# One message-passing layer on one core: the last quad of a turn tile by tile, its register loads in other quads, a last gather of 5 rows

## The chip, the cores and the metric

The kernel runs on one core of a Trainium2 chip. The metric is the device time of one execution in microseconds (us); lower is better. The profile is one execution recorded by the hardware profiler. Engines are named as in the profile: PE is the matrix engine (PEld its weight load), DVE the vector engine, ACT the scalar engine, POOL the engine that issues the gathers, SP the one that issues the other transfers. A "q" behind a name (DVEq, SPq) is that engine's instruction queue.

## The reference, cut to what matters

3,125 nodes with 128 features, 53,125 edges sorted by destination. The features of the source node of each edge are multiplied by weights computed from the edge's length encoding, and summed per destination.

```
h  = relu(layernorm(x))
y  = node_attr * (h @ W_l1)                      # a table of 3125 rows
w  = silu(edge_lengths @ W_fc1) @ W_fc2          # 4 x 32 weights per edge
ys = y[src]                                      # the gather
f  = concat(w1*ys0*ea0, w4*dot(ys1,ea1), w2*ys0*ea1, w3*ys1*ea0)
agg = segment_sum(f, dst)
out = x + c_s * node_attr * (h @ W_sc) + c_x * node_attr * (agg @ W_l2)
```

## The kernel before, in words

The edges are cut into tiles of 128 (one edge per partition), four tiles make a quad, eight quads (j = 0 to 7, one after the other in the code) make a turn, and 13 turns are run by a loop on every engine: 104 quads, 416 tiles. The edge list is padded from 53,125 to 53,248: the very last tile holds 5 edges and 123 padding rows whose index is 0.

The order on each engine is written out by hand, and engines meet through semaphores:

- **POOL** gathers the rows of y for one tile with one indirect DMA, L346, four per quad, into one of 8 slots of y_src. Quads 0 to 3 come out of x directly (L332), the other 100 out of the table in memory. Before a quad's four gathers, POOL waits until the indices of that quad were staged (idx_staged, counted up by ACT) and until the slot's earlier quad was used (y_free, counted up by DVE behind its products, L683).
- **ACT** does one silu for each quad (L419) and then copies four columns of indices to idx_now (stage, L367) for the quad seven places ahead; the copy waits until DVE has counted up y_free for the quad before.
- **DVE**, for quad j: loads the quad's window base from base_row into a register (L660), waits for the quad's weights and its gather, makes the products in three instructions over four tiles (L672, L675, L678), adds the window sums of the quad before into agg (L608), counts y_free up, and builds the four selection matrices of the next quad (L564, four instructions). In two quads of a turn it also stages and clears a finished chunk (L620, L627), and two quads on adds it to the output (L636). In quad 7 it loads two more registers, last_base and first (L664, L666), which only the code behind the loop uses.
- **PE**, for quad j: the second matmul of the weights of quad j+1 (L777), the first one of quad j+2 (L772), then the aggregation of quad j: four matmuls per half over the four tiles (L828 when the first half of the products is there, L832 when all are).
- Behind the loop PE runs one matmul without use (L842), DVE adds the last window sums (L608), stages two chunks, PE maps them, DVE adds them to the output (L636), and SP stores both together (L319).

The quad behind the last one does not exist, but its selection matrices and weights are still computed by the same code.

Of the kernel before, what the change touches and what calls it, by code (L numbers as in the profile page):

```python
# [64 lines left out]
WARM_END = 1  # L65
# [4 lines left out]
assert SLOTS_C == 2 * PAIRS and PAIRS > TURNS  # L70

# [33 lines left out]
def edge_conv_program(nc, x, consts, fc1_w, src_idx, dst_tiles, dst_quads,  # L105
# [7 lines left out]
    with ctx:  # L113
# [107 lines left out]
        gathered = [sem(f"gathered{j}") for j in range(SLOTS)]  # L221
# [52 lines left out]
        def _(sp):  # L274
# [41 lines left out]
            with nc.sync.Fori(0, PAIRS - first) as k:  # L316
                sp.wait_ge(flushed, (rounds * TURNS + k) * 2 + 4)
                c = last_pairs(first + k) * 2
                sp.dma_start(out_rows[:, bass.ds(c, 2), :],  # L319
                             out_sb[:, bass.ds(c, 2), :]).then_inc(s_out, 16)  # L320
                sp.wait_ge(s_out, stores * 16 + k * 16 + 16)
                sp.sem_inc(landed, 1)

        @block.gpsimd
        def _(pool):
# [32 lines left out]
            for j in range(BODY - EARLY):  # L358
                gather(j, rounds * QUADS + j)
# [84 lines left out]
        def _(dve):  # L444
# [198 lines left out]
            with nc.vector.Fori(0, rounds) as r:  # L643
# [10 lines left out]
                with nc.vector.Fori(0, TURNS) as b:  # L654
                    turn = r * TURNS + b
                    for j in range(BODY):
# [10 lines left out]
                        dve.wait_ge(fc2_done, step + 1)  # L667
                        dve.wait_ge(gathered[j], turn * (16 * TQ) + 16 * TQ)
                        w = w_ps[i][:, :].rearrange("p (t k u) -> p t k u", t=TQ, k=4)
                        y = y_src[:, j, :, 0:FEAT].rearrange("p t (k u) -> p t k u", k=4)  # L670
                        pr = prod[:, i, :, :, :].rearrange("p t a (k u) -> p t a k u", k=4)
                        nc.vector.tensor_tensor(  # L672
                            pr[:, :, :, 0, :], w[:, :, 0:2, :],
                            y[:, :, 0:1, :].to_broadcast([P, TQ, 2, MUL]), ALU.mult)
                        nc.vector.tensor_tensor(  # L675
                            pr[:, :, 0, 1:4, :], w[:, :, 2:3, :].to_broadcast([P, TQ, 3, MUL]),
                            y[:, :, 1:4, :], ALU.mult).then_inc(prod_a_done, 1)
                        nc.vector.tensor_tensor(  # L678
                            pr[:, :, 1, 1:4, :], w[:, :, 3:4, :].to_broadcast([P, TQ, 3, MUL]),
                            y[:, :, 1:4, :], ALU.mult).then_inc(prod_b_done, 1)  # L680
                        add_sums(base, 1 - i, step)
                        dve.wait_ge(prod_b_done, step + 1)
                        dve.sem_inc(y_free, 1)  # L683
# [20 lines left out]
        def _(pe):  # L704
# [110 lines left out]
            with nc.tensor.Fori(0, rounds) as r:  # L815
                with nc.tensor.Fori(0, TURNS) as b:
                    for j in range(BODY):
# [8 lines left out]
                        pe.wait_ge(prod_a_done, step + 1)  # L826
                        for t in range(TQ):
                            nc.tensor.matmul(agg_ps[i][:, 0:WIN], prod[:, i, t, 0, :], sel[:, i, t, 0, :],  # L828
# [101 lines left out]
```

## Time and profile before

| | |
|---|---|
| median of 3 runs | 545.52 us (543.83 to 546.67) |
| the profiled execution's own time | 542.75 us |
| its span in the trace | 540.6 us |
| mean granted PE clock | 0.968 of full speed |
| busy: PE, DVE, ACT, POOL | 458.9, 361.7, 109.3, 399.2 us |

The times in the rows below count from the start of the span, 540.6 us long; 2.15 us of the execution's own time lie around it. Busy time is time in which an engine executes; waiting and the issue of an instruction are not in it.

### The profile page before, as it was taken

The numbers are of one execution on the slowest core, as the hardware profiler recorded it, in microseconds if no ns is written. First come the engines' busy times: TensorE is split into PE (matmuls) and PEld (weight loads), VectorE is DVE, ScalarE is ACT, GpSimd is POOL, SyncE is SP. The second block draws the span as 40 slices with busy tenths as digits, with TensorE's granted clock in tenths as the row PEclk, the third lists the DMA queues.
The fourth block names the chain that finished last, engine by engine and source line by source line (L and its number), as shares of the span: only waits on it lengthen the run. The fifth ranks groups of instructions, "written<-read, shape, count | busy, mean of one in ns | idle before, by whom it ended". The sixth has DMA issues, their size and how long they took to land.

```text
span 540.6 us, 10831 instructions
## 1 busy us (share of the span) xinstructions
PE 458.9 (85%) x3141; PEld 378.8 (70%) x3141; DVE 361.7 (67%) x1042; ACT 109.3 (20%) x286; POOL 399.2 (74%) x424
## 2 busy tenths in 40 slices
PE   6887999999987878977897788889787888777986
PEld 5775888888866667766676666777666676666865
DVE  6887878787775575575566566566656665765764
ACT  6871112121111111111111111111111111111110
POOL 7776777777777777777777777777777777777770
PEclk9989999999999998899899999899999899999889
DMA  9881221222112122122212122122222222212221
GB/s 249 268 316 50 55 62 50 63 53 63 53 49 63 53 53 62 49 53 63 53 49 63 53 53 63 50 52 63 53 53 58 53 53 63 53 50 62 53 53 29
DMA packets 25245, 38.73 MB, mean 72 GB/s; under 512 B 7213, under 2 KB 17581, under 8 KB 24853
## 3 DMA queue, kind: packets, MB, share of 16 engines
q0 software_dynamic: 13312, 27.30, 19.3%
q1 hardware_dynamic: 11925, 11.34, 6.5%
q8 instruction: 3, 0.05, 0.0%
q14 instruction: 5, 0.04, 0.0%
HBM read 35.13 MB, written 3.47 MB: 71 GB/s over the span
## 4 chain that ended last, share of the span: by engine, by line
POOL 56%; issue 21%; PE 12%; DVE 5%; DMA 2%; DVEq 2%; POOLq 1%; SPq 0%
POOL y_src L346 53%; PE agg_ps L832 3%; POOL y_src L332 3%; PE fc_ps L772 2%; PE agg_ps L828 2%; PE w_ps L777 2%; DVE prod L675 1%; DVE sel L564 1%; DVE prod L678 1%; DMA y_src<-x_dram,idx_sb 1%; DVEq L660 1%; DMA y_src<-y_table,idx_now 1%; POOLq L343 1%; PE flush_ps L811 1%; PE win_ps L759 1%
## 5 line engine op out<-in xcount | busy, mean ns | idle before, releaser
L346 POOL DMA_INDIRECT y_src<-y_table,idx_now x400 | 378.7, 947 | 123.6 <-issue 121.4
L828 PEld LDWEIGHTS agg_ps<-sel,prod 128*128 128x128 f32 x832 | 103.2, 191 | 142.9 <-issue 142.8
L828 PE MATMUL agg_ps<-sel,prod 128*128 128x42 f32 x832 | 107.9, 280 | 68.5 <-DVE prod L675 68.1
L672 DVE TENSOR_TENSOR prod<-w_ps,y_src 128x256 f32<-128x256 f32 x104 | 44.2, 425 | 152.8 <-DMA y_src<-y_table,idx_now 128.7
L564 DVE SCALAR_TENSOR_TENSOR sel<-win_ps,dst_rel,ea_sb 128x168 f32<-128x168 f32 x416 | 134.4, 386 | 5.9
L419 ACT ACTIVATE h_sb<-fc_ps 128x512 f32<-128x512 f32 x105 | 62.8, 598 | 351.2 <-PE fc_ps L772 351.2
L832 PE MATMUL agg_ps<-sel,prod 128*128 128x126 f32 x832 | 121.3, 290 | 0.0
L777 PE MATMUL w_ps<-c_sb,h_sb 128*128 128x128 f32 x840 | 117.5, 285 | 2.0 <-DVE out_sb L589 2.0
L772 PE MATMUL fc_ps<-len_sb,fc_sb 128*128 (+1 forms) x212 | 110.0, 601 | 0.0
L777 PEld LDWEIGHTS w_ps<-c_sb,h_sb 128*128 128x128 f32 x840 | 107.3, 200 | 2.6 <-issue 2.4
L832 PEld LDWEIGHTS agg_ps<-sel,prod 128*128 128x128 f32 x832 | 103.7, 196 | 0.0
L678 DVE TENSOR_TENSOR prod<-w_ps,y_src 128x384 f32<-128x384 f32 x104 | 57.0, 548 | 0.0
L675 DVE TENSOR_TENSOR prod<-w_ps,y_src 128x384 f32<-128x384 f32 x104 | 57.0, 548 | 0.0
L608 DVE TENSOR_TENSOR agg<-agg,agg_ps 128x168 f32 x105 | 33.6, 320 | 0.2 <-PE agg_ps L832 0.2
L772 PEld LDWEIGHTS fc_ps<-len_sb,fc_sb 128*128 128x128 f32 x212 | 33.0, 196 | 0.0
L367 ACT COPY idx_now<-idx_sb 128x4 int32 (+1 forms) x107 | 20.3, 191 | 58.5 <-DVEq L683 58.0
L811 PE MATMUL flush_ps<-c_sb,stage_sb 128*128 128x64 f32 x162 | 24.1, 291 | 0.0
L811 PEld LDWEIGHTS flush_ps<-c_sb,stage_sb 128*128 128x128 f32 x162 | 23.5, 218 | 0.0
L332 POOL DMA_INDIRECT y_src<-x_dram,idx_sb x16 | 15.2, 952 | 4.9 <-issue 4.6
L627 DVE COPY agg<-blank 128x512 f32 x26 | 11.2, 429 | 3.8 <-DVE stage_sb L620 0.9
L620 DVE COPY stage_sb<-agg 128x512 f32 x28 | 12.3, 441 | 0.3 <-DVE agg L608 0.3
L806 PE MATMUL flush_ps<-c_sb,stage_sb 128*128 128x128 f32 x54 | 11.8, 305 | 0.5 <-DVE stage_sb L620 0.5
(92 smaller groups left out, 159.8 us busy)
## 6 DMA issues: line engine op xcount, KB each, us to landing
y_src<-y_table,idx_now POOLq DMA_INDIRECT x400, 2.5
len_sb<-lengths_dram SPq DMA_DIRECT2D x3, 1024.0 KB, 11.9
out_dram<-out_sb SPq DMA_DIRECT2D x14, 128.0 KB, 1.9
y_table<-xn SPq DMA_DIRECT2D x6, 256.0 KB
ea_sb<-edge_at_dram SPq DMA_DIRECT2D x1, 840.0 KB, 6.5
out_sb<-x_dram SPq DMA_DIRECT2D x1, 832.0 KB, 7.9
out_sb<-x_dram SPq DMA_DIRECT2D x1, 512.0 KB, 5.0
fc_sb<-fc_w_dram SPq DMA_DIRECT2D x1, 512.0 KB, 8.5
```

Source lines behind the costliest of these rows:

```text
L346: pool.indirect_dma_start(y_src[:, slot, t, 0:FEAT], None, y_table[:, :], bass.IndirectOffsetOnAxis(idx_now[:, slot, t:t + 1], 0),).then_i ...
L419: nc.scalar.activation(h_sb[:, i, :], fc1_ps[i][:, :], ACT.Silu, scale=C_FC1).then_inc(silu_done, 1)
L564: last = nc.vector.scalar_tensor_tensor(sel[:, i, t, :, :], places.unsqueeze(1).to_broadcast([P, NK, WIN]), dst_rel[:, bass.ds(col + t, 1) ...
L608: nc.vector.tensor_tensor(here, here, agg_ps[i][:, 0:NK * WIN].rearrange("p (k n) -> p k n", k=NK), ALU.add).then_inc(summed, 1)
L672: nc.vector.tensor_tensor(pr[:, :, :, 0, :], w[:, :, 0:2, :], y[:, :, 0:1, :].to_broadcast([P, TQ, 2, MUL]), ALU.mult)
L675: nc.vector.tensor_tensor(pr[:, :, 0, 1:4, :], w[:, :, 2:3, :].to_broadcast([P, TQ, 3, MUL]), y[:, :, 1:4, :], ALU.mult).then_inc(prod_a_d ...
L678: nc.vector.tensor_tensor(pr[:, :, 1, 1:4, :], w[:, :, 3:4, :].to_broadcast([P, TQ, 3, MUL]), y[:, :, 1:4, :], ALU.mult).then_inc(prod_b_d ...
L772: nc.tensor.matmul(fc1_ps[i][:, :], fc1_sb[:, group, :], len_sb[:, col], start=True, stop=True).then_inc(fc1_done, 1)
L777: last = nc.tensor.matmul(w_ps[i][:, t * P:(t + 1) * P], h_sb[:, i, t * P:(t + 1) * P], fc2_sb[:, :], start=True, stop=True)
L811: last = nc.tensor.matmul(cols, stage_sb[:, 1 + d, half, :], wd, start=False, stop=(d == 2))
L828: nc.tensor.matmul(agg_ps[i][:, 0:WIN], prod[:, i, t, 0, :], sel[:, i, t, 0, :], start=(t == 0), stop=(t == TQ - 1))
L832: last = nc.tensor.matmul(agg_ps[i][:, WIN:NK * WIN], prod[:, i, t, 1, :], sel[:, i, t, 1:NK, :].rearrange("p k n -> p (k n)"), start=(t = ...
```

## The change

Four edits:

- **Quad 7 by tiles.** Its four gathers raise four semaphores (tile_gathered) instead of one. DVE makes the products tile by tile, three small instructions each, as the tiles land, and adds the sums of quad 6 behind the second tile. PE aggregates tile by tile, and the first weight matmul of quad j+2 moves behind the aggregation.
- **Register loads.** Quad 7 loads no register: its own base is loaded in quad 5, last_base and first are loaded in quad 0.
- **The very last gather** has 5 rows instead of 128.
- **Behind the loop** the matmul without use is gone, and SP stores the two last chunks in two transfers, each as soon as its half is done.

The diff, cut to its core:

```
-WARM_END = 1
+LAST = EDGES - (TILES - 1) * P
...
             with nc.sync.Fori(0, PAIRS - first) as k:
-                sp.wait_ge(flushed, (rounds * TURNS + k) * 2 + 4)
                 c = last_pairs(first + k) * 2
-                sp.dma_start(out_rows[:, bass.ds(c, 2), :],
-                             out_sb[:, bass.ds(c, 2), :]).then_inc(s_out, 16)
+                for half in range(2):
+                    sp.wait_ge(flushed, (rounds * TURNS + k) * 2 + 3 + half)
+                    sp.dma_start(out_rows[:, bass.ds(c + half, 1), :],
+                                 out_sb[:, bass.ds(c + half, 1), :]).then_inc(s_out, 16)
...
-            def gather(j, step):
+            def gather(j, step, rows=P):
...
+                    n = rows if t == TQ - 1 else P
                     pool.indirect_dma_start(
-                        y_src[:, slot, t, 0:FEAT], None, y_table[:, :],
-                        bass.IndirectOffsetOnAxis(idx_now[:, slot, t:t + 1], 0),
-                    ).then_inc(gathered[slot], 16)
+                        y_src[0:n, slot, t, 0:FEAT], None, y_table[:, :],
+                        bass.IndirectOffsetOnAxis(idx_now[0:n, slot, t:t + 1], 0),
+                    ).then_inc(gathered[slot] if slot < SLOTS - 1 else tile_gathered[t], 16)
...
-                        base = nc.vector.value_load(base_row[0:1, bass.ds(quad, 1)],
-                                                    min_val=0, max_val=SLOTS_C * P - WIN)
-                        if j == BODY - 1:
+                        if j < BODY - 1:
+                            base = nc.vector.value_load(base_row[0:1, bass.ds(quad, 1)],
+                                                        min_val=0, max_val=SLOTS_C * P - WIN)
+                        else:
+                            base = next_base
+                        if j == BODY - 3:
+                            next_base = nc.vector.value_load(base_row[0:1, bass.ds(quad + 2, 1)],
+                                                             min_val=0, max_val=SLOTS_C * P - WIN)
+                        if j == 0:
                             last_base = nc.vector.value_load(base_row[0:1, QUADS:QUADS + 1],
...
+                            dve.wait_ge(fc2_done, step + 1)
+                            for t in range(TQ):
+                                dve.wait_ge(tile_gathered[t], turn * 16 + 16)
...
+                                nc.vector.tensor_tensor(
+                                    pr[:, :, 0, :], w[:, 0:2, :], y[:, 0:1, :].to_broadcast([P, 2, MUL]), ALU.mult)
+                                first_half = nc.vector.tensor_tensor(
+                                    pr[:, 0, 1:4, :], w[:, 2:3, :].to_broadcast([P, 3, MUL]), y[:, 1:4, :], ALU.mult)
+                                second_half = nc.vector.tensor_tensor(
+                                    pr[:, 1, 1:4, :], w[:, 3:4, :].to_broadcast([P, 3, MUL]), y[:, 1:4, :], ALU.mult)
+                                if t < TQ - 1:
+                                    second_half.then_inc(tile_done, 1)
+                                if t == 1:
+                                    add_sums(base, 1 - i, step)
...
-                        fc1(bass.ds((b + (j + 2) // BODY) * QE, QE), (j + 2) % BODY, i)
+                        if j < BODY - 1:
+                            fc1(bass.ds((b + (j + 2) // BODY) * QE, QE), (j + 2) % BODY, i)
...
+                            for t in range(TQ):
+                                if t < TQ - 1:
+                                    pe.wait_ge(tile_done, turn * (TQ - 1) + t + 1)
+                                else:
+                                    pe.wait_ge(prod_b_done, step + 1)
+                                nc.tensor.matmul(agg_ps[i][:, 0:WIN], prod[:, i, t, 0, :], sel[:, i, t, 0, :],
+                                                 start=(t == 0), stop=(t == TQ - 1), skip_group_check=True)
...
-            for _ in range(WARM_END):
-                last = nc.tensor.matmul(w_ps[1][:, :], ones[:, :], h_t[:, 0:4, :].rearrange("p c f -> p (c f)"),
-                                        start=True, stop=True)
```

How instructions stand on DVE at the entry of a turn, quad 0, before (TENSOR_LOAD loads a register):

```order
L654 UNCONDITIONAL_BRANCH [waits moved]
L654 ISA
L660 TENSOR_LOAD base_row
L660 ISA x2
L667 ISA
L668 ISA [waits fc2_done]
L672 TENSOR_TENSOR prod<-w_ps,y_src 128x8x32 [waits gathered0]
```

The same place in the changed kernel:

```order
L659 UNCONDITIONAL_BRANCH [waits moved]
L659 ISA
L666 TENSOR_LOAD base_row
L666 ISA x2
L675 TENSOR_LOAD base_row
L675 ISA x2
L677 TENSOR_LOAD again
L677 ISA x2
L679 ISA
L680 ISA [waits fc2_done]
L684 TENSOR_TENSOR prod<-w_ps,y_src 128x8x32 [waits gathered0]
```

Two loads with the small instructions behind them now stand ahead of the first product of every turn. Next DVE in quad 7, before, from the quad's register loads to the first selection matrix of the next quad:

```order
L660 TENSOR_LOAD base_row
L660 ISA x2
L664 TENSOR_LOAD base_row
L664 ISA x2
L666 TENSOR_LOAD again
L666 ISA x2
L672 TENSOR_TENSOR prod<-w_ps,y_src 128x8x32 [waits gathered7,fc2_done]
L675 TENSOR_TENSOR prod<-w_ps,y_src 128x4x96
L678 TENSOR_TENSOR prod<-w_ps,y_src 128x4x96
L608 TENSOR_TENSOR agg<-agg,agg_ps 128x4x42
L564 ISA [waits prod_b_done]
L564 SCALAR_TENSOR_TENSOR sel<-win_ps,dst_rel,ea_sb 128x168
```

The same place in the changed kernel, from the second tile on:

```order
L704 TENSOR_TENSOR prod<-w_ps,y_src 128x2x32 [waits tile_gathered1]
L706 TENSOR_TENSOR prod<-w_ps,y_src 128x96
L708 TENSOR_TENSOR prod<-w_ps,y_src 128x96
L613 ISA [waits summed,agg_done]
L613 TENSOR_TENSOR agg<-agg,agg_ps 128x4x42
L704 TENSOR_TENSOR prod<-w_ps,y_src 128x2x32 [waits tile_gathered2]
L704 TENSOR_TENSOR prod<-w_ps,y_src 128x2x32 [waits tile_gathered3]
L706 TENSOR_TENSOR prod<-w_ps,y_src 128x96
L708 TENSOR_TENSOR prod<-w_ps,y_src 128x96
L569 ISA [waits prod_b_done]
L569 SCALAR_TENSOR_TENSOR sel<-win_ps,dst_rel,ea_sb 128x168
```

The loads are gone from quad 7, the addition of the sums stands between the second and the third tile, and the selection matrices still follow the last product.

## Rows read from the trace of the kernel before

**Rows 1.** Costliest groups: instructions with count, busy us, mean ns, idle before, releaser.

```profile
L346 POOL DMA_INDIRECT y_src<-y_table,idx_now x400 | 378.7, 947 | 123.6 <-issue 121.4
...
L672 DVE TENSOR_TENSOR prod<-w_ps,y_src 128x256 f32<-128x256 f32 x104 | 44.2, 425 | 152.8 <-DMA y_src<-y_table,idx_now 128.7
...
L419 ACT ACTIVATE h_sb<-fc_ps 128x512 f32<-128x512 f32 x105 | 62.8, 598 | 351.2 <-PE fc_ps L772 351.2
```

**Rows 2.** Waits of POOL from 50 to 527 us: total us, times, longest.

```profile
POOL y_src L346 <- issue: 115.5, 379, 0.3
POOL y_src L346 <- DVEq L683: 0.6, 2, 0.3
POOL y_src L346 <- ACT idx_now L367: 0.3, 1, 0.3
```

**Rows 3.** Timeline, entry of the first turn: start, length, engine, line.

```profile
43.84 0.13 DVE L648 COPY base_row<-base_row 1x1 int32<-1x1 int32 x1
...
45.55 0.42 DVE L672 TENSOR_TENSOR prod<-w_ps,y_src 128x256 f32<-128x256 f32 x1 [1.26 <-PE w_ps L777]
45.81 0.94 POOL L346 DMA_INDIRECT y_src<-y_table,idx_now  x1 [0.30 <-issue]
...
46.35 0.55 DVE L678 TENSOR_TENSOR prod<-w_ps,y_src 128x384 f32<-128x384 f32 x1
...
47.09 0.19 ACT L367 COPY idx_now<-idx_sb 128x4 int32 x1 [0.96 <-DVEq L683]
...
48.09 0.94 POOL L346 DMA_INDIRECT y_src<-y_table,idx_now  x1 [1.33 <-ACT idx_now L367]
```

**Rows 4.** Chain of waits from 70 to 74 us, quad 7: start, length, what.

```profile
71.11 0.32 DVEq L664
...
71.74 0.31 DVEq L666
...
72.53 0.13 DVE prod L672
```

**Rows 5.** Timeline of the last two quads and the end.

```profile
522.39 0.94 POOL L346 DMA_INDIRECT y_src<-y_table,idx_now  x1 [0.30 <-issue]
...
524.98 0.42 DVE L672 TENSOR_TENSOR prod<-w_ps,y_src 128x256 f32<-128x256 f32 x1 [1.94 <-DMA y_src<-y_table,idx_now]
...
527.38 0.94 POOL L346 DMA_INDIRECT y_src<-y_table,idx_now  x1 [0.30 <-issue]
...
527.84 0.34 DVE L636 SCALAR_TENSOR_TENSOR out_sb<-flush_ps,c_sb,out_sb 128x128 f32 x1
...
530.97 0.42 DVE L672 TENSOR_TENSOR prod<-w_ps,y_src 128x256 f32<-128x256 f32 x1 [2.79 <-DMA y_src<-y_table,idx_now]
531.31 0.55 DVE L675 TENSOR_TENSOR prod<-w_ps,y_src 128x384 f32<-128x384 f32 x1
531.77 0.55 DVE L678 TENSOR_TENSOR prod<-w_ps,y_src 128x384 f32<-128x384 f32 x1
...
532.00 1.06 PE L828 MATMUL agg_ps<-sel,prod 128*128 128x42 f32 x8 [1.02 <-DVE prod L675]
532.24 0.32 DVE L608 TENSOR_TENSOR agg<-agg,agg_ps 128x168 f32 x1
532.63 1.29 DVE L564 SCALAR_TENSOR_TENSOR sel<-win_ps,dst_rel,ea_sb 128x168 f32<-128x168 f32 x4
...
534.16 0.33 DVE L608 TENSOR_TENSOR agg<-agg,agg_ps 128x168 f32 x1 [0.25 <-PE agg_ps L832]
```

**Rows 6.** The gathers L346 from 500 us on: issue to landing.

```profile
DMA to landing us min/median/max: 2.5/2.5/3.5
```

**Rows 7.** Timeline: three mapping matmuls, a slow stretch, then the end.

```profile
523.49 1.38 PE L811 MATMUL flush_ps<-c_sb,stage_sb 128*128 128x64 f32 x6
...
535.72 0.78 PE L811 MATMUL flush_ps<-c_sb,stage_sb 128*128 128x64 f32 x6
```

**Rows 8.** DMA view, 515 to 541 us: GB/s in 40 slices of 0.65 us.

```profile
GB/s 101 0 101 0 101 0 101 0 101 0 101 25 76 32 69 44 57 82 19 88 13 38 142 80 43 0 0 0 0 0 0 0 0 0 0 0 0 202 0 0
```

More of the change, by code:

```diff
@@ L220, in edge_conv_program @@
         quads_begun = sem("quads_begun")
-        gathered = [sem(f"gathered{j}") for j in range(SLOTS)]
+        gathered = [sem(f"gathered{j}") for j in range(SLOTS - 1)]
+        tile_gathered = [sem(f"tile_gathered{t}") for t in range(TQ)]
+        tile_done = sem("tile_done")
         fc1_done = sem("fc1_done")
@@ L358, in _ @@
             for j in range(BODY - EARLY):
-                gather(j, rounds * QUADS + j)
+                gather(j, rounds * QUADS + j, P if j < BODY - EARLY - 1 else LAST)
         @block.scalar
@@ L672, in _ @@
[L672 to L680, printed above, removed]
@@ L822, in _ @@
                         fc2((j + 1) % 2)
-                        fc1(bass.ds((b + (j + 2) // BODY) * QE, QE), (j + 2) % BODY, i)
+                        if j < BODY - 1:
+                            fc1(bass.ds((b + (j + 2) // BODY) * QE, QE), (j + 2) % BODY, i)
                         pe.wait_ge(sel_done, step + 1)
-                        pe.wait_ge(prod_a_done, step + 1)
-                        for t in range(TQ):
-                            nc.tensor.matmul(agg_ps[i][:, 0:WIN], prod[:, i, t, 0, :], sel[:, i, t, 0, :],
-                                             start=(t == 0), stop=(t == TQ - 1))
@@ L830, in _ @@
-                        pe.wait_ge(prod_b_done, step + 1)
-                        for t in range(TQ):
-                            last = nc.tensor.matmul(agg_ps[i][:, WIN:NK * WIN], prod[:, i, t, 1, :],
-                                                    sel[:, i, t, 1:NK, :].rearrange("p k n -> p (k n)"),
-                                                    start=(t == 0), stop=(t == TQ - 1))
+                        if j < BODY - 1:
+                            pe.wait_ge(prod_a_done, step + 1)
+                            for t in range(TQ):
+                                nc.tensor.matmul(agg_ps[i][:, 0:WIN], prod[:, i, t, 0, :], sel[:, i, t, 0, :],
+                                                 start=(t == 0), stop=(t == TQ - 1))
+                            pe.wait_ge(prod_b_done, step + 1)
+                            for t in range(TQ):
+                                last = nc.tensor.matmul(agg_ps[i][:, WIN:NK * WIN], prod[:, i, t, 1, :],
+                                                        sel[:, i, t, 1:NK, :].rearrange("p k n -> p (k n)"),
+                                                        start=(t == 0), stop=(t == TQ - 1))
+                        else:
+                            turn = r * TURNS + b
+                            for t in range(TQ):
+                                if t < TQ - 1:
+                                    pe.wait_ge(tile_done, turn * (TQ - 1) + t + 1)
+                                else:
+                                    pe.wait_ge(prod_b_done, step + 1)
+                                nc.tensor.matmul(agg_ps[i][:, 0:WIN], prod[:, i, t, 0, :], sel[:, i, t, 0, :],
+                                                 start=(t == 0), stop=(t == TQ - 1), skip_group_check=True)
+                                last = nc.tensor.matmul(agg_ps[i][:, WIN:NK * WIN], prod[:, i, t, 1, :],
+                                                        sel[:, i, t, 1:NK, :].rearrange("p k n -> p (k n)"),
+                                                        start=False, stop=(t == TQ - 1), skip_group_check=True)
@@ L835, in _ @@
                         last.then_inc(agg_done, 1)
+                        if j == BODY - 1:
+                            fc1(bass.ds((b + (j + 2) // BODY) * QE, QE), (j + 2) % BODY, i)
                         for k, at in enumerate(FLUSH_AT):
@@ L839, in _ @@
                                 linear(k, n, flush_ps, n + 1)
-            for _ in range(WARM_END):
-                last = nc.tensor.matmul(w_ps[1][:, :], ones[:, :], h_t[:, 0:4, :].rearrange("p c f -> p (c f)"),
-                                        start=True, stop=True)
-            last.then_inc(s_warm, 1)
             with nc.tensor.Fori(0, PAIRS - first) as k:
```

35 lines of the change are left out of this document (26 added, 9 removed).

## The prediction, made before the changed kernel ran

> **What bounds the kernel now.** I read first the costliest groups [rows 1]. POOL's 400 gathers are busy 947 ns each and stand behind 0.30 us of "issue" each (121.4 us over some 400), so one gather costs 1.25 us and 400 cost 500 us of a span of 540.6 us. The DVE row says the same from the other side: before its first product DVE idles 152.8 us in all, 128.7 of it for the gather. Then I asked who holds POOL up [rows 2]. From 50 to 527 us nothing does: its waits are the plain issue gap, and the three others are no longer than that gap. So POOL, once it is past 50 us, runs at its own pace to the last gather, and whatever DVE, PE or ACT do in the turns is hidden as long as they do not hold a slot for several quads. Two places are left where work off POOL counts: what happens before 50 us, and what follows the last gather.
>
> Before 50 us there is one real wait [rows 3]. The gather at 45.81 ends at 46.75; the next starts at 48.09, after 1.33 us instead of 0.30, so 1.03 us are lost. It belongs to quad 8, whose indices ACT may stage only when DVE has used quad 0. The chain reads: DVE's third product of quad 0 starts at 46.35 and ends at 46.90, ACT copies the indices at 47.09, POOL starts at 48.09. Everything that delays quad 0 on DVE delays POOL by as much, and POOL never makes it up.
>
> After the last gather [rows 5]: it starts at 527.38, DVE starts the products at 530.97, PE the aggregation at 532.00, the last sums are added at 534.16, and from there the end is a chain of staging, mapping, adding and storing.
>
> **The change part by part.**
>
> *Loads in quad 0.* Two register loads now stand ahead of quad 0's first product. In quad 7 of the first turn, where nothing else held DVE, the second of those loads starts 0.63 us after the first (71.11, 71.74), and the product starts 0.79 us after that [rows 4]; quad 0 pays that tail already. So 2 x 0.63 = 1.26 us. Bounds: 0, if the queue had them done under the instruction ahead, and 2 x 0.79 = 1.58. I take 1.26, since in the first turn the loads can only start when the base row has been written, and quad 0's product waits for nothing else: its weights and its gather are early. POOL's wait grows from 1.03 to 2.29 us, the stream from the 17th gather on is 1.26 us late, and the last gather starts at 528.64. **Cost +1.26.** In the 12 other turns the two loads stand in the time in which DVE waits for its gather (128.7 us over all 104 quads, 1.24 us a quad on the mean [rows 1]); a late product there holds a slot that POOL wants only eight quads later. Without that cover each would cost 1.26 us a turn.
>
> *Load in quad 5, no load in quad 7.* The same cover hides the 0.63 us in quad 5. In the last quad the loads taken out stood in the wait from 528.18 (end of L636) to 530.97, so taking them out brings nothing by itself, but it lets DVE begin with the first tile at once.
>
> *Products by tile.* The three instructions over four tiles start 0.34 and 0.46 us apart and last 0.42, 0.55 and 0.55 us for 256, 384 and 384 elements [rows 5]. Between 256 and 384 the spacing grows by 0.12 and the length by 0.123, so by lines through these two points 64 elements take a spacing of 0.16 and 96 take 0.19; the full lengths are 0.24 and 0.27. A tile is then 0.16 + 0.19 + 0.19 = 0.54 us, the last one 0.62 to its end. These sizes are outside the rows, so bounds: three times the shortest DVE row, 0.13 [rows 3], gives 0.39 a tile; no overlap at all gives 0.78. I take 0.54, as every pair of products in the rows overlaps by about 0.09. In the first 12 turns the extra time, 4 x 0.54 against 0.34 + 0.46 + 0.46, lies under POOL as above.
>
> *PE in quad 7.* The moved weight matmul and its silu (598 ns [rows 1]) now follow the aggregation, so the weights of quad j+2 come later once a turn. POOL has eight slots in hand and DVE needs these weights a quad later; nothing on the path. Without the cover it would be the silu plus the matmul behind it, about 1 us a turn.
>
> *Last gather.* All gathers at the end land 2.5 us after their start, the very last 3.5 [rows 6]. It is the one with 123 equal indices, and I take it that those cost the 1.0. With 5 rows I let it land at 2.5, usable by DVE at 2.59 as for the quad before (522.39 to 524.98 [rows 5]): 528.64 + 2.59 = 531.23. Bounds: 3.59 (nothing gained), and 0.94 less if POOL's own time went with the rows. The Trainium skill, in "DMA: Bandwidth & Descriptors", section "Anatomy of one DMA — SWDGE (gpsimd) path", puts a DMA at a fixed 2.0 us plus bytes over 436 GB/s; by that 64 KB are an estimated 0.15 us and 5 rows would save no more than that. The rows do not bear it out for this gather, since equal bytes took 2.5 and 3.5.
>
> *The last quad put together.* DVE ends quad 102 with L636, before at 527.84 + 0.34 = 528.18, now 1.26 later at 529.44. Tiles 0 and 1 have landed (two and three gathers before the last). Tile 0 to 529.98, tile 1 to 530.52, the sums of quad 102 0.39 (532.24 to 532.63 before) to 530.91, tile 2 to 531.45, tile 3 to 532.07. The last landing, 531.23, is earlier than tile 3's turn, so **DVE and no longer the gather is late**. PE needs only one tile behind that, a quarter of its 16 passes: before, they ran from 532.00 to shortly ahead of 534.16, some 2.0 us, so 0.5; with the 0.14 from a product's end to PE's start (531.86 to 532.00) it is ready by 532.7. But DVE does not add the sums then: ahead of it stand the four selection matrices of a quad that does not exist. They start 0.31 behind the end of the last product (531.77 + 0.55 = 532.32 to 532.63), at 532.38, last 1.29, to 533.67, and the addition follows 0.24 later at the most (533.92 to 534.16), at 533.91. Before it was 534.16: **-0.25**. The 1.5 us that PE saves are mostly covered by those matrices, which before ran beside PE.
>
> *Store.* The first chunk's store goes out 0.8 us ahead, the second at the same place in the chain with half the bytes. All bytes of the old store move within one 0.65 us slice [rows 8], so half of them save at most about 0.3; bounds 0 and -0.6. **-0.2.**
>
> *The matmul without use* ran beside DVE's L608; the moved weight matmul takes its place.
>
> **Sum:** -0.25 - 0.2 = -0.45 us, with the 1.26 inside the first term. For the profiled execution, 542.75 (2.15 around the span), that is 542.3. The median shown is 545.52, 2.8 above that execution, so the forecast is 545.52 - 0.45 = **545.1 us**; its own range by tile price and landing is 544.3 to 546.0.
>
> **The rivals.**
>
> 1. *The loads do not reach POOL.* If they run under something, the stream is not late and L636 ends at 528.18. Then tile 3 could start at 530.19, after its landing at 529.97, and the addition comes at 532.65: -1.51 - 0.2 = -1.7, **543.8**. For it: a register load is queue work. Against: quad 0's own load lies open in the 1.26 us before the product [rows 3].
> 2. *Small products do not overlap* (slower). Each takes its full length, 0.78 a tile, between L636 and the last addition: 4 x 0.24 = +0.96, sum +0.5, **546.0**. It decides from 0.65 us a tile on, where the 0.45 are gone. Against it is the overlap of every pair before.
> 3. *The last landing stays long*, as by the page's fixed cost (above): 528.64 + 3.59 - 0.15 = 532.08 against tile 3's 531.45, +0.6, **545.7**. Against it the 2.5 of all other gathers.
> 4. *A slow stretch of PE falls on the end.* One ended shortly before: six mapping matmuls took 1.38 us there and 0.78 at the end [rows 7]. For two chunks, with the two wider matmuls of each, some 1.7 us at the worst, 0.8 for half of it: **546.2**.
> 5. *The gain of the tiles shows in full*, if the matrices did not stand in the way: the addition at about 532.8 instead of 533.91, a further -1.1, **544.0**. Against it: the order on DVE has them ahead of the addition.
>
> **How the numbers follow.** Forecast 0.50; rival 1 0.17, rival 2 0.12, rival 3 0.07, rival 4 0.07, rival 5 0.04, something unnamed 0.03. About 0.5%, 2.7 us, is what a measurement of this kernel can tell from no change: the three runs alone spread over 2.8 us. No case above comes to 2.7 us. So 0.09 for faster, nearly all out of rivals 1 and 5 with a low median; 0.06 for slower out of rivals 2 and 4; 0.85 for the same. The range takes in 543.8 and 546.2 and half a microsecond of spread on each side: 543.3 to 546.7.
>
> **What would show it.** In the profile after: POOL's wait in front of quad 8 at about 2.3 instead of 1.03 us over the gap, and the last gather's start near 528.6 (rival 1: near 527.4); spacing of the tile products 0.16 to 0.19; the last landing 2.5 or less; the last addition of sums directly behind the selection matrices, near 533.9, with PE done a microsecond earlier. The prediction is wrong if POOL waits on DVE or ACT in the turns after 50 us, which would say that the slots do not cover the longer quad 7, or if the stream of gathers itself changes its pace.

## The result, and the profile after

The changed kernel takes 541.64 us in the median of 10 runs (540.06 to 543.78); the kernel before, on the same chip, 543.91 us (543.46 to 546.70, 10 runs). The ratio is 0.9943, with a 95% interval of 0.9924 to 0.9962: 3.1 us faster, give or take 1.0, which is how the means lie (541.63 and 544.69); the medians lie 2.3 us apart. Forecast were 0.45 us, with 0.85 on no measurable change.

The profiled execution took 540.46 us, its span 538.5, 2.1 us less than the span before. Cut at two events the difference is:

| | before | after | |
|---|---|---|---|
| span start to last gather's start | 527.38 | 527.43 | +0.05 |
| last gather's start to the last addition of sums | 6.78 | 5.03 | -1.75 |
| that addition to the end of the span | 6.44 | 6.04 | -0.40 |

The bound has not moved. In the costliest groups of the changed kernel, POOL's gathers keep count, length and issue gap [rows 1]:

```profile
L351 POOL DMA_INDIRECT y_src<-y_table,idx_now x400 | 379.1, 948 | 123.3 <-issue 117.6
...
L684 DVE TENSOR_TENSOR prod<-w_ps,y_src 128x256 f32<-128x256 f32 x91 | 38.7, 425 | 139.5 <-DMA y_src<-y_table,idx_now 115.1
```

POOL's waits from 50 to 527 us (total us, times, longest) have the same three lines as before [rows 2], none longer than the gap of 0.3: the slower quad 7 and PE's later weights hold no gather.

```profile
POOL y_src L351 <- issue: 112.7, 370, 0.3
POOL y_src L351 <- ACT idx_now L372: 2.7, 9, 0.3
POOL y_src L351 <- DVEq L695: 0.6, 2, 0.3
```

At the entry of the first turn the chain of waits (start, length, what) shows the two moved loads where they were put, L675 and L677, the first 0.64 us behind quad 0's own load, the second 0.62 us behind the first, all ahead of the first product:

```profile
42.11 0.33 DVEq L666
...
42.75 0.30 DVEq L675
...
43.37 0.30 DVEq L677
...
44.28 0.13 DVE prod L684
```

But POOL does not wait for that product. The timeline of the same kernel has the first gather from the table, ACT's copy of the indices of quad 8, the gather in front of quad 8:

```profile
27.64 0.98 POOL L351 DMA_INDIRECT y_src<-y_table,idx_now  x1 [1.72 <-DMA y_table<-xn]
...
45.83 0.19 ACT L372 COPY idx_now<-idx_sb 128x4 int32 x1 [2.12 <-DVEq L695]
...
47.63 0.94 POOL L351 DMA_INDIRECT y_src<-y_table,idx_now  x1 [0.30 <-issue]
```

The gather in front of quad 8 started 1.80 us after ACT's copy, behind the plain gap; before it started 1.00 after the copy, and that copy was what it waited for [rows 3]. Two things differ from the execution profiled before: the stream of gathers itself began later (27.64 against 26.63, since the table's rows landed later), and DVE reached quad 0 earlier in spite of the loads (44.28 against 45.55).

The end of the changed kernel in its timeline, from the last gather on:

```profile
527.43 0.88 POOL L351 DMA_INDIRECT y_src<-y_table,idx_now  x1 [0.30 <-issue]
...
527.79 0.34 DVE L641 SCALAR_TENSOR_TENSOR out_sb<-flush_ps,c_sb,out_sb 128x128 f32 x1
...
528.05 0.21 DVE L704 TENSOR_TENSOR prod<-w_ps,y_src 128x64 f32<-128x64 f32 x1
528.18 0.25 DVE L706 TENSOR_TENSOR prod<-w_ps,y_src 128x96 f32<-128x96 f32 x1
...
528.34 0.25 DVE L708 TENSOR_TENSOR prod<-w_ps,y_src 128x96 f32<-128x96 f32 x1
...
528.50 0.21 DVE L704 TENSOR_TENSOR prod<-w_ps,y_src 128x64 f32<-128x64 f32 x1
...
529.69 0.33 DVE L613 TENSOR_TENSOR agg<-agg,agg_ps 128x168 f32 x1 [0.64 <-PE agg_ps L868]
...
530.40 0.21 DVE L704 TENSOR_TENSOR prod<-w_ps,y_src 128x64 f32<-128x64 f32 x1
...
531.25 1.29 DVE L569 SCALAR_TENSOR_TENSOR sel<-win_ps,dst_rel,ea_sb 128x168 f32<-128x168 f32 x4 [0.31 <-DVE prod L708]
...
532.46 0.32 DVE L613 TENSOR_TENSOR agg<-agg,agg_ps 128x168 f32 x1
```

The order is the predicted one: two tiles, the sums of quad 102, two tiles, the selection matrices, the last sums. A tile takes 0.45 us (528.05 to 528.50). The fourth tile (530.40) does not wait for its gather. The one wait in it, 0.64 us ahead of the sums of quad 102, is for PE, whose granted clock was half speed, its level of 1.2 GHz, some five microseconds earlier. The windows show it (time, busy us of PE, PEld, DVE, ACT, POOL, then the clock):

```profile
522.00:523.00 1.00, 1.00 (x6) 1.00 (x6) 0.94 (x5) 0.17 (x1) 0.69 (x2) 0.52 0.21 53
523.00:524.00 1.00, 1.00 (x6) 1.00 (x6) 0.37 (x2) 0.00 (x0) 0.69 (x2) 0.50 0.05 12
```

Nine of the profiles below and here have quad 7 by tiles and the gather of 5 rows. In four of them (this one, e6, e10, e11) the clock stood at half speed somewhere between 522 and 528 us, and these four take 5.03 to 5.05 us from the last gather to the last sums; the five others, at full clock there, take 4.25 to 4.36. Both profiles of the changed kernel itself, this one and e10, are among the four.

The gathers L351 from 500 us on, which before took up to 3.5 us from issue to landing [rows 6]:

```profile
DMA to landing us min/median/max: 2.0/2.2/2.5
```

### The profile page after: what moved, and what is told of

Its sections match the earlier page's. It is cut to its first block, busy times and chain, and to the rows that moved or that the text cites. A ratio compares the mean times of both kernels' runs of the same rounds, so it can differ in the third digit from the quotient of the medians.

```text
span 538.5 us, 10974 instructions
## 1 busy us (share of the span) xinstructions
PE 458.0 (85%) x3139; PEld 377.1 (70%) x3139; DVE 368.4 (68%) x1159; ACT 108.3 (20%) x286; POOL 399.7 (74%) x424
## 4 chain that ended last, share of the span: by engine, by line
POOL 40%; PE 26%; issue 17%; DVE 8%; DVEq 3%; DMA 3%; POOLq 1%; ACT 1%; ACTq 0%
POOL y_src L351 37%; PE agg_ps L868 6%; PE w_ps L811 5%; PE agg_ps L864 5%; PE fc_ps L806 5%; POOL y_src L336 3%; DMA y_src<-y_table,idx_now 2%; DVE prod L687 2%; PE flush_ps L845 2%; PE agg_ps L881 2%; DVE sel L569 1%; DVEq L666 1%; DVE prod L690 1%; PE agg_ps L879 1%; DVE agg L632 1%
## 5 line engine op out<-in xcount | busy, mean ns | idle before, releaser
L351 POOL DMA_INDIRECT y_src<-y_table,idx_now x400 | 379.1, 948 | 123.3 <-issue 117.6
L864 PEld LDWEIGHTS agg_ps<-sel,prod 128*128 128x128 f32 x728 | 91.1, 193 | 124.8 <-issue 124.6
L864 PE MATMUL agg_ps<-sel,prod 128*128 128x42 f32 x728 | 95.3, 282 | 60.3 <-DVE prod L687 59.8
L684 DVE TENSOR_TENSOR prod<-w_ps,y_src 128x256 f32<-128x256 f32 x91 | 38.7, 425 | 139.5 <-DMA y_src<-y_table,idx_now 115.1
L811 PE MATMUL w_ps<-c_sb,h_sb 128*128 128x128 f32 x840 | 116.2, 282 | 10.2 <-ACT h_sb L424 8.2
L811 PEld LDWEIGHTS w_ps<-c_sb,h_sb 128*128 128x128 f32 x840 | 104.8, 196 | 20.8 <-ACT h_sb L424 18.2
L868 PE MATMUL agg_ps<-sel,prod 128*128 128x126 f32 x728 | 107.6, 293 | 0.0
L868 PEld LDWEIGHTS agg_ps<-sel,prod 128*128 128x128 f32 x728 | 92.2, 198 | 0.0
L690 DVE TENSOR_TENSOR prod<-w_ps,y_src 128x384 f32<-128x384 f32 x91 | 49.9, 548 | 0.0
L687 DVE TENSOR_TENSOR prod<-w_ps,y_src 128x384 f32<-128x384 f32 x91 | 49.8, 548 | 0.0
L881 PE MATMUL agg_ps<-sel,prod 128*128 128x126 f32 x104 | 23.7, 314 | 0.0
L879 PE MATMUL agg_ps<-sel,prod 128*128 128x42 f32 x104 | 17.4, 251 | 0.1
L879 PEld LDWEIGHTS agg_ps<-sel,prod 128*128 128x128 f32 x104 | 15.7, 191 | 1.5 <-DVE prod L708 1.2
```

What stands on the lines that cost most here:

```text
L351: pool.indirect_dma_start(y_src[0:n, slot, t, 0:FEAT], None, y_table[:, :], bass.IndirectOffsetOnAxis(idx_now[0:n, slot, t:t + 1], 0),).th ...
L684: nc.vector.tensor_tensor(pr[:, :, :, 0, :], w[:, :, 0:2, :], y[:, :, 0:1, :].to_broadcast([P, TQ, 2, MUL]), ALU.mult)
L687: nc.vector.tensor_tensor(pr[:, :, 0, 1:4, :], w[:, :, 2:3, :].to_broadcast([P, TQ, 3, MUL]), y[:, :, 1:4, :], ALU.mult).then_inc(prod_a_d ...
L690: nc.vector.tensor_tensor(pr[:, :, 1, 1:4, :], w[:, :, 3:4, :].to_broadcast([P, TQ, 3, MUL]), y[:, :, 1:4, :], ALU.mult).then_inc(prod_b_d ...
L811: last = nc.tensor.matmul(w_ps[i][:, t * P:(t + 1) * P], h_sb[:, i, t * P:(t + 1) * P], fc2_sb[:, :], start=True, stop=True)
L868: last = nc.tensor.matmul(agg_ps[i][:, WIN:NK * WIN], prod[:, i, t, 1, :], sel[:, i, t, 1:NK, :].rearrange("p k n -> p (k n)"), start=(t = ...
```

## The experiments

The theory after the result: the loads cost on DVE what was forecast, but POOL often comes to quad 8 later than DVE lets it, so that they cost the kernel little; the rest is a tail that is shorter than forecast. The rival: the loads cost 1.26 us in every execution, and the tail gained that much more. Three chips were used; each ratio is against the kernel before on the same chip, whose median was 545.72 (first four), 544.04 (next four) and 545.47 us (last four).

**1. The loads alone, in the kernel before** (e1).

```
-                        if j == BODY - 1:
+                        if j == 0:
```

> The kernel before with one edit: the loads of last_base and first stand in quad 0 instead of quad 7. Theory A (the prediction's step: two loads delay quad 0's products by 1.26 us, and the gather stream with them): 1.26 us slower than before, ratio 1.002, and in the profile the gather in front of quad 8 starts 0.8 us behind ACT's copy with a wait of some 2.3 us over the plain gap. Theory B (that gather has slack over quad 0 in most executions, because the prologue's transfers land at varying times): ratio 1.000, no wait there or one under 1 us, although quad 0's first product stands 1.26 us later behind the base row. Either way the last quad's register loads are gone from the wait for the last gather, which gives nothing.

546.21 us, ratio 1.0006 (0.9986 to 1.0025). In its profile the stream began at 29.12, the copy of quad 8's indices came at 46.84, and the gather at 49.20 behind the plain gap: POOL did not wait for quad 0. One quad later it did wait, for ACT's copy of the indices of quad 9 (timeline):

```profile
54.02 0.18 ACT L367 COPY idx_now<-idx_sb 128x4 int32 x1
...
55.02 0.94 POOL L346 DMA_INDIRECT y_src<-y_table,idx_now  x1 [1.13 <-ACT idx_now L367]
```

That is 1.13 - 0.30 = 0.83 us over the gap, which the kernel before does not have there. So the loads cost nothing in front of quad 8 in that execution, and up to 0.83 in front of quad 9. The interval alone does not exclude 1.26 us.

**2. The changed kernel with these loads in quad 3** (e2).

```
-                        if j == 0:
+                        if j == 3:
```

> The changed kernel with one edit: the two loads stand in quad 3 instead of quad 0. Theory A: 1.26 us faster than the changed kernel, ratio to before near 0.992. Theory B: the same as the changed kernel, ratio to before 0.994, at the most 0.5 us from the executions in which quad 0 does hold the gather of quad 8.

542.40 us, ratio 0.9939 (0.9917 to 0.9962), beside 0.9943 of the changed kernel: 0.2 us by the ratios and not 1.26, though two intervals of 1 us to either side cannot tell these apart. Its end, where PE ran at full speed, is the undisturbed tail (timeline):

```profile
529.53 0.89 POOL L351 DMA_INDIRECT y_src<-y_table,idx_now  x1 [0.30 <-issue]
...
529.95 0.34 DVE L641 SCALAR_TENSOR_TENSOR out_sb<-flush_ps,c_sb,out_sb 128x128 f32 x1
...
530.21 0.21 DVE L704 TENSOR_TENSOR prod<-w_ps,y_src 128x64 f32<-128x64 f32 x1
...
530.67 0.21 DVE L704 TENSOR_TENSOR prod<-w_ps,y_src 128x64 f32<-128x64 f32 x1
...
531.13 0.32 DVE L613 TENSOR_TENSOR agg<-agg,agg_ps 128x168 f32 x1
531.37 0.22 DVE L704 TENSOR_TENSOR prod<-w_ps,y_src 128x64 f32<-128x64 f32 x1
...
531.83 0.21 DVE L704 TENSOR_TENSOR prod<-w_ps,y_src 128x64 f32<-128x64 f32 x1
...
532.13 0.25 DVE L708 TENSOR_TENSOR prod<-w_ps,y_src 128x96 f32<-128x96 f32 x1
532.68 1.29 DVE L569 SCALAR_TENSOR_TENSOR sel<-win_ps,dst_rel,ea_sb 128x168 f32<-128x168 f32 x4 [0.31 <-DVE prod L708]
...
533.89 0.32 DVE L613 TENSOR_TENSOR agg<-agg,agg_ps 128x168 f32 x1
```

From the last gather to the last sums 4.36 us, against 6.78 before. Here, too, the fourth tile waits for nothing.

**3. The 5-row gather alone, in the kernel before** (e3).

```
-                gather(j, rounds * QUADS + j)
+                gather(j, rounds * QUADS + j, P if j < BODY - EARLY - 1 else EDGES - (TILES - 1) * P)
```

> The kernel before with one edit: the very last gather has 5 rows. In the kernel before DVE waits for that gather, so what it saves shows in full. Theory A (the prediction took 1.0 us, the last landing falling from 3.5 to the usual 2.5): ratio 0.998, DVE's last products start about 2.6 us after the last gather instead of 3.6. Rival (5 rows save no more than the movement of 64 KB): 0.15 us, ratio 1.000. If the 5 rows also land sooner than a full gather, as the 2.0 us at the least in the changed kernel's profile hints, 1.5 us, ratio 0.997.

543.78 us, ratio 0.9958 (0.9936 to 0.9980). In its timeline the products start 2.40 us after the last gather, not 3.59 as before [rows 5], and the sums come 5.60 after it:

```profile
530.01 0.88 POOL L346 DMA_INDIRECT y_src<-y_table,idx_now  x1 [0.30 <-issue]
...
532.41 0.42 DVE L672 TENSOR_TENSOR prod<-w_ps,y_src 128x256 f32<-128x256 f32 x1 [1.51 <-DMA y_src<-y_table,idx_now]
...
535.61 0.33 DVE L608 TENSOR_TENSOR agg<-agg,agg_ps 128x168 f32 x1 [0.24 <-PE agg_ps L832]
```

6.78 - 5.60 = 1.18 us from the landing alone, near the 1.0 of Theory A. The time gained by the ratio, 2.3 us, is about twice that, which this profile does not explain; the interval reaches down to 1.1.

**4. The changed kernel with a last gather of 128 rows** (e4).

```
-                gather(j, rounds * QUADS + j, P if j < BODY - EARLY - 1 else LAST)
+                gather(j, rounds * QUADS + j, P)
```

> The changed kernel with one edit undone: the last gather has 128 rows again. The prediction had DVE's tile 3 begin behind tile 2 and not behind the landing, with 0.2 us to spare; a landing 1.0 us later then costs 0.6 to 0.8 us against the changed kernel, ratio to before 0.9955. If DVE's own order sets the end by more than that, the cost is 0; if the end hangs on the landing alone, 1.0 to 1.5 us.

545.40 us, ratio 0.9990 (0.9966 to 1.0013): the gain is gone within the interval. Against experiment 2 on the same chip that is 2.3 us (1.1 to 3.6, by the means of the runs), well over the 0.6 to 0.8 expected. Its timeline:

```profile
528.21 0.95 POOL L351 DMA_INDIRECT y_src<-y_table,idx_now  x1 [0.30 <-issue]
...
531.74 0.23 DVE L704 TENSOR_TENSOR prod<-w_ps,y_src 128x64 f32<-128x64 f32 x1 [1.17 <-DMA y_src<-y_table,idx_now]
...
533.81 0.32 DVE L613 TENSOR_TENSOR agg<-agg,agg_ps 128x168 f32 x1
...
535.56 1.38 PE L845 MATMUL flush_ps<-c_sb,stage_sb 128*128 128x64 f32 x6
```

Now the fourth tile waits 1.17 us for its gather and the sums come after 5.60 us: tiles without the shorter landing are worth 1.18 as well. With both, 2.42 (experiment 2): the two add up. This profile also shows the mapping at half speed (1.38 us against 0.78 before [rows 7]); that is not in the 5.60. From the last sums to the end it takes 7.79 us, against 6.03 to 6.16 in the eight other profiles with stores by halves. So in this execution the later landing costs 1.24 us of tail and the slow end 1.7 more. The matmul without use, which before ran behind the loop, is gone here; no run puts it back, so whether it would have kept PE at full clock is not known.

**5. Four more loads in quad 0 of the changed kernel** (e5), which are of no use.

```
+                            for _ in range(4):
+                                nc.vector.value_load(again[0:1, 0:1], min_val=FIRST_PAIR, max_val=TURNS)
```

> The changed kernel with four more register loads in quad 0, 2.52 us more ahead of its first product. Theory A (each load there delays the gather stream): 2.5 us slower than the changed kernel, ratio to before 0.999. Theory B (the gather of quad 8 has slack, of 0.8 us in the changed kernel's profile, 0.5 in that with the loads in quad 3, and only what goes beyond it is paid): a wait in front of quad 8 of some 1.7 us, between 0.5 and 2.5 by when the stream started in that execution, that gather 1.0 us behind the start of ACT's copy, and 1 to 2 us slower, ratio 0.996 to 0.998. If quad 0 holds nothing at all: no wait, ratio 0.994.

543.53 us, ratio 0.9990 (0.9978 to 1.0002): 0.0047 above the changed kernel's ratio, 2.6 us for four loads of 0.63 = 2.5. The two ratios come from two chips; against experiment 7, on the same chip and with two loads in quad 0 and held lengths, it is 2.1 us, give or take 0.9. In the profile the stream began at 28.47, the copy came at 49.08, and POOL waited 1.61 us over the gap, as Theory B had it, but then 1.32 us more in front of quad 9. So the time came out as by Theory A, the wait in front of quad 8 as by Theory B. Loads do reach POOL once DVE is late enough, at quad 8 and again at quad 9.

**6 and 7. The three large loads of edge lengths held until the table's stores have landed**, with the register loads in quad 3 (e6) and in quad 0 (e7). On SP, ahead of those loads:

```
+            sp.wait_ge(s_table, 16 * len(GROUPS))
```

> The changed kernel with the two loads in quad 3, and SP sends the three large loads of edge lengths only when all stores of the table have landed. In the profiles so far the first gather out of the table starts between 26.6 and 30.2 us, waiting for those stores, which share the transfer engines with 3 MB of lengths. Theory B: the stream starts near 26.6 every time, quad 8's gather then waits for quad 0 (up to 1.0 us, as in the profile before), and 0.5 to 1.5 us are gained over the changed kernel: ratio 0.992. Rival (the stores are late for another reason, or the lengths then come too late for PE's loop): stream start as before, ratio 0.994 or more.

> The same delay of the lengths, with the two loads left in quad 0 as in the changed kernel. With an early stream the slack is gone, so here the loads should cost what the prediction said: quad 8's gather waits 1.26 us longer than with the loads in quad 3, some 1.3 to 2.3 us, and the ratio is 0.002 above that one, near 0.9945. Rival (the loads cost nothing even then): the same wait and ratio as with the loads in quad 3.

540.11 us, 0.9925 (0.9907 to 0.9943), and 541.30 us, 0.9946 (0.9929 to 0.9962). Between the two, on one chip, lie 1.2 us (0.2 to 2.3, by the means), which is what the expectation had for the loads in quad 0. The profiles do not show it that way: POOL waited 1.05 us in front of quad 8 and nothing in front of quad 9 in e6, 0.39 and 0.42 in e7. The stream began at 26.79 in e6's profile and at 29.00 in e7's, so holding the loads does not by itself make the table land early.

**8. The padding rows with 123 different indices, in the kernel before** (e8).

```
-    src_p = padded(src, E)
+    src_p = np.concatenate([src, np.arange(E - EDGES, dtype=src.dtype)])
```

> The kernel before with one edit in the input: the 123 padding rows of the last tile have 123 different indices instead of 0; the gather keeps its 128 rows. If the equal indices make the last landing long, it falls from 3.5 to the usual 2.5 us, and DVE's last products start about 2.6 us behind the last gather: 1.0 us faster, ratio 0.998. If it is long because it is the last, or because a store runs beside it, 3.5 us and ratio 1.000.

542.54 us, ratio 0.9964 (0.9948 to 0.9980). The gathers from 500 us on, issue to landing:

```profile
DMA to landing us min/median/max: 2.4/2.5/2.5
```

The landing of 3.5 us is gone with as many rows and bytes as before; the sums come 5.72 us after the last gather (533.81 - 528.09). So the equal indices were the 1.0 us, and the 5 rows add 5.72 - 5.60 = 0.12. Here, too, the time gained by the ratio, 2.0 us (1.1 to 2.8), is more than the 6.78 - 5.72 = 1.06 of the tail.

**9. The two last chunks stored at once, in the changed kernel** (e9): the lines of SP as they were before.

> The changed kernel with the two last chunks stored in one transfer, as before. If the halves are worth what the profiles show from the last addition of sums to the end of the span (6.44 to 6.50 before, 6.04 to 6.11 with halves): 0.3 to 0.4 us above the changed kernel, and 6.4 to 6.5 in its profile. As predicted: 0.2. If the halves bring nothing: 0, and 6.04 to 6.11.

543.30 us, ratio 0.9961 (0.9941 to 0.9981). From the last sums to the end 6.35 us, 0.2 to 0.3 above the 6.03 to 6.16 of halves. The changed kernel beside it (experiment 10) is 1.5 us faster by the medians, 1.3 (0.3 to 2.4) by the means. In the two profiles the difference lies at the entry and not at the store: the last gather starts at 530.54 in e9 and at 528.51 in e10. What the other executions did is not known. In the profile of experiment 3, with one store as well, that store took longer (issue to landing):

```profile
DMA to landing us min/median/max: 2.4/2.4/2.4
```

It was 2.3 in e8, and 1.8 in e9 and before; halves took 1.5 to 1.9 (e5, e10, e11). So halves save about 0.3 in one execution and up to 0.9 in another.

By chance e9's profile is also the case for which the forecast was made: an early stream and a late DVE. Its timeline:

```profile
26.83 0.95 POOL L350 DMA_INDIRECT y_src<-y_table,idx_now  x1 [0.79 <-issue]
...
42.84 0.94 POOL L350 DMA_INDIRECT y_src<-y_table,idx_now  x1 [1.31 <-ACT idx_now L371]
...
47.56 0.42 DVE L683 TENSOR_TENSOR prod<-w_ps,y_src 128x256 f32<-128x256 f32 x1 [2.49 <-issue]
...
49.10 0.19 ACT L371 COPY idx_now<-idx_sb 128x4 int32 x1 [2.20 <-DVEq L694]
50.10 0.94 POOL L350 DMA_INDIRECT y_src<-y_table,idx_now  x1 [2.57 <-ACT idx_now L371]
```

POOL waits 2.57 - 0.31 = 2.26 us in front of quad 8; forecast were 2.29. That the two are so close is luck: DVE's product came 0.75 us later than forecast (47.56 for 46.81), and the stream had lost about as much, mostly by a wait in front of quad 7 (42.84) of 1.31 - 0.30 = 1.01 us that was 0.35 before.

**10, 11 and 12. The changed kernel, e2 and e6 once more, on one chip.**

> The changed kernel once more, to stand on the same chip as the three others. Theory A (the loads of quad 0 are paid only in executions in which the stream of gathers starts early): ratio to before 0.994 to 0.9955, and within 0.4 us of the kernel that has the loads in quad 3. Rival B (the loads are paid in full in every execution): the kernel with the loads in quad 3 is faster than this one by 1.26 us.

> The changed kernel with last_base and first loaded in quad 3. Theory A: 0 to 0.4 us below the changed kernel beside it. Rival B: 1.26 us below it.

> Loads in quad 3 and, on SP, the three large loads of edge lengths held until the table's stores have landed. Theory A: POOL waits ahead of the stream for the table's stores, and what SP moves beside them makes them late; the stream starts earlier in more executions: 0.6 to 1.5 us below the kernel with the loads in quad 3 alone. Rival: the stores land when they land whatever SP moves, and the earlier gain was chance: within 0.4 us of it.

541.80 us, 0.9943 (0.9918 to 0.9967); 541.72 us, 0.9936 (0.9904 to 0.9967); 541.35 us, 0.9919 (0.9889 to 0.9950). Loads in quad 0 against quad 3: 0.08 us by the medians, 0.4 by the ratios, 0.4 by the means with 1.1 to either side, which does not exclude 1.26. Three pairs on one chip each put a time on the loads in quad 0: experiment 1 against the kernel before 0.2 us (give or take 0.9), 10 against 11 0.4 (1.1), 7 against 6 1.2 (1.1). Weighted by their scatter they give an estimate of 0.6 us, give or take 0.5: neither nothing nor, most likely, 1.26 in every execution. The held length loads bring 0.4 us by the medians of 12 against 11, 0.9 by the ratios; no interval tells it from nothing. The version of experiments 6 and 12 has the lowest ratio on both chips, and beats the kernel before; that it beats the changed kernel is not shown.

What varies at the entry was then read from all profiles. POOL's gather in front of quad 8 starts 20.0 us after the first gather from the table, or 1.0 us after ACT's copy, whichever is later (within 0.25 us in all 14). Both times vary. The stream began between 26.6 and 30.2 us, in eleven profiles held by the landing of the table's stores; in the three others (before, e4, e9) the row names only the issue. DVE's time follows PE: at full clock DVE's product of quad 0, less its moved loads, starts at 43.0 to 44.2 us (8 profiles), and at 45.5 to 46.7 in the 6 where PE fell to half speed around 33 us. Two of those profiles in a window (columns as above), first e9, then e11:

```profile
33.00:34.00 1.00, 1.00 (x6) 1.00 (x6) 1.00 (x4) 1.00 (x5) 0.91 (x1) 0.50 1.03 402
```

```profile
33.00:34.00 1.00, 1.00 (x7) 0.76 (x6) 1.00 (x5) 1.00 (x5) 0.70 (x2) 1.00 1.00 406
```

How long PE idled just ahead of that stretch does not tell the cases apart: 1.23 us in e9 and 0.98 in e2, at half speed after it; 1.24 in the changed kernel and 0.98 in e11, at full speed after it.

The second wait, in front of quad 9, stands in five profiles (e1, e4, e5, e7, e9), and all five have loads in quad 0. In these five ACT's copy for quad 9 came 5.4 to 7.2 us after its copy for quad 8, where it mostly came after 3.8; PE ran at half speed for some microseconds between 43 and 54 us, and ACT's silu, which stands ahead of the copy, waited for PE. In e11 and e12 the copy was as late (6.1 and 6.2 us) with the loads in quad 3, and POOL did not wait. So the wait seems to take both, a slow PE and a late quad 0; no run parts them.

| profile | stream begins | PE clock, 32 to 34 us | product of quad 0 | wait over the gap at quad 8 | at quad 9 | last gather to last sums |
|---|---|---|---|---|---|---|
| before | 26.63 | 0.50 | 45.55 | 1.03 | 0 | 6.78 |
| changed | 27.64 | 1.00 | 44.28 | 0 | 0 | 5.03 |
| e1 | 29.12 | 1.00 | 45.30 | 0 | 0.83 | 6.79 |
| e2 | 28.46 | 0.50 | 45.53 | 0 | 0 | 4.36 |
| e3 | 30.15 | 0.50 from 33 on | 46.73 | 0 | 0 | 5.60 |
| e4 | 26.84 | 1.00 | 44.85 | 0.45 | 0.42 | 5.60 |
| e5, six loads | 28.47 | 1.00 | 47.53 | 1.61 | 1.32 | 4.32 |
| e6 | 26.79 | 0.50 | 45.63 | 1.05 | 0 | 5.04 |
| e7 | 29.00 | 0.50 | 47.06 | 0.39 | 0.42 | 4.25 |
| e8 | 29.03 | 1.00 | 43.96 | 0 | 0 | 5.72 |
| e9 | 26.83 | 0.50 in 33 to 34 | 47.56 | 2.26 | 0.43 | 4.31 |
| e10 | 28.64 | 1.00 | 45.35 | 0 | 0 | 5.03 |
| e11 | 28.45 | 1.00 | 43.91 | 0 | 0 | 5.05 |
| e12 | 28.78 | 1.00 | 44.18 | 0 | 0 | 4.34 |

Of the six profiles with two loads in quad 0 (changed, e1, e4, e7, e9, e10), taking 1.26 us off the product's start would have given POOL 0, 0, 0.45, 0.39, 1.26 and 0 in front of quad 8: 0.35 us on the mean. If the waits in front of quad 9 had gone with it, it would have given 0, 0.83, 0.87, 0.81, 1.26 and 0: 0.63. Both are estimates from six executions of five kernels.

## Why the prediction was wrong

**What bounds the kernel: right** past 50 us, but for the wait in front of quad 9, between 52 and 57 us, in five of the profiles. A wait of POOL after 50 us was one of the prediction's own signs of being wrong; it is not in the changed kernel's two profiles.

**"Everything that delays quad 0 on DVE delays POOL by as much, and POOL never makes it up": the step that failed.** The loads' price on DVE was right (42.75, 43.37, 0.63 each), that they lie open was right, and in the one execution with both conditions the wait was 2.26 for the forecast 2.29, by luck so closely. But that wait was read from one execution [rows 3] and taken for a property of the kernel. It holds only where the stream begins early or PE slows DVE; elsewhere POOL comes to quad 8 later than DVE, and two loads are hidden there. So +1.26 becomes +0.35 to +0.63 by the profiles, about +0.6 by the times. Rival 1, that the loads do not reach POOL, came nearer, for another reason than its own: they do not run under something on DVE, POOL is late for itself. Its 1.03 us before were part of the same chance.

**The tail: right in order, 0.91 us too long where PE ran at full clock, 0.24 where it came late (5.03).** Forecast from the last gather to the last sums were 533.91 - 528.64 = 5.27 us, measured 4.36 (e2). The differences are small and all of one sign: the first tile starts 0.26 after L641 does, not at its end (-0.12 with L641 itself, 0.42 after the gather for 0.46); each tile takes 0.46 and not 0.54 (four times -0.08); the sums between the tiles take 0.24 of DVE's time and not 0.39 (-0.15); the addition starts 1.21 us after the matrices and not 1.53 (-0.32), since it overlaps their end as the small instructions overlap one another. A tile's 0.46 lies halfway between the 0.54 taken and the lower bound of 0.39. The 0.24 behind the matrices was in the rows a wait for PE [rows 5] and went away with it. Rival 2, no overlap, is refuted: three products start 0.13 and 0.16 apart and are 0.21 and 0.25 long.

**Landing: right.** That equal indices made the 3.5 us is shown by experiment 8, that the landing would then be hidden by experiments 2 and 4. The Trainium skill, in "DMA: Bandwidth & Descriptors", section "Anatomy of one DMA — SWDGE (gpsimd) path", has the time of a DMA as a fixed part plus its bytes, by which equal bytes land alike. The traces do not agree for this gather: the same 128 rows' worth of bytes landed after 3.5 us with equal indices and after 2.5 with different ones. Rival 3, that the last landing stays long, falls with the 2.40 us of experiment 3.

**"The gain of the tiles shows in full": no.** The matrices stand ahead of the last sums and cover PE, as forecast.

**Store: -0.2 was small**: by the profiles about 0.3 where one store lands in 1.8 us and up to 0.9 where it takes 2.4.

**PE's slow stretches: right as a risk.** In four of nine profiles one cost about 0.7 us of the tail (5.03 against 4.36), and in e4 one fell on the mapping and cost 1.7.

Put together: -0.45, less 0.63 to 0.91 at the entry (1.26 less what the profiles left of it), less 0.24 to 0.91 in the tail, less 0.1 to 0.7 for the store, gives -1.4 to -3.0 us. Measured were -3.1 (interval -2.1 to -4.1): the terms account for it at their upper end, and part of it may lie elsewhere, as in experiments 3 and 8, which gained more than their tails show. Why the table's stores land early in one execution and 3 us later in another is not settled, nor what the matmul without use was worth.

## What to carry to other kernels

A wait of a microsecond at the meeting of two streams, seen in one execution, is a race between them and not a price: look at what sets either side in several profiles, look for the next meeting behind it (here quad 9), and give the cost a chance and not a fixed size. In a row of short instructions on DVE, the spacing of their starts counts and not their lengths; and a wait named behind a long instruction may be another engine's and vanish with it. A padded tile whose rows all read one table row can be dearer than its bytes (here by 1.0 us); cut it short or spread its indices.

## What was not expected of the hardware

- A gather of 128 rows of which 123 read the same table row landed after 3.5 us (before, e4) and with 123 different rows after 2.5 (e8). With 5 rows DVE could start 2.40 us after it (e3) instead of 3.59. POOL was busy with it for 0.94 to 0.95 us with 128 rows and for 0.88 to 0.89 with 5, so rows hardly count on POOL.
- The same store of two chunks landed 1.8 us after its issue in two profiles (before, e9) and 2.3 to 2.4 in two others (e8, e3).
- The first gather from the table began anywhere from 26.6 to 30.2 us in executions of nearly the same code, without moving the result by as much, since part of it is made up in front of quad 8.
- The 400 gathers themselves do not keep one pace: in the seven profiles in which POOL waited nowhere, the last one started 499.1 to 501.1 us after the first. Two of them are of the same code (e2 and e11, on two chips) and differ by 1.2 us, as much as the loads' price.
